# Output projection, gate logits and row statistics moved from a stage of their own into the attention loop of a ViT layer with top-1 experts

## What was changed

- The output projection runs inside the attention's loop: from pass 2 on, each pass of group g does two of the 19 tiles; the pass behind the last group does four, and three follow behind the loop.
- h and the bias are no longer added by TensorE but by VectorE (`add_bo`, `add_rows`). The statistics are taken there too.
- The gate's logits have columns of their own: the projection has 264 columns, 8 of them Wo times the gate. The part of the logits that comes from h is computed in stage 1 from `xn_hi` and `xn_lo` (`gate_cols`, with the gate's weights padded to 128 output rows, in 512 columns at a time), brought back to tokens once (`gate_prep`), and held in `h_tok`'s columns 256 to 263. The mean and the reciprocal deviation are applied to all logits at once behind the last tile.
- `outT` lies over `xn_hi`. Experts 6, 2 and 5 are loaded during the attention, 3, 4, 7 and then the bias b2 behind the last tile; the wait for b2 is in stage 4's first tile.

The diff, cut (a line of "..." marks what is left out; the removed functions `residual` and `stats` are in the kernel above, and of memory layout only little is shown):

```diff
...
+
+        CST = 16 * 7
+        XG = 4 * P
+        WO_T = WEMB + WQKV
...
+        LAST = 2 * NG
         W2S = KD * FF + (KF - KS) * D
         HB = KP // 2
...
-            sp.wait_ge(S.out_ready, NG)
-            for e in range(2, 6):
-                load_expert(e, S.wff_in)
-            for c in range(5):
-                i, n = 4 * c, min(4, NT - 4 * c)
+            sp.wait_ge(S.woT_mm, 1)
+            sp.wait_ge(S.w_split, 5)
+            load_expert(6, S.wff_in)
+
+            def save_rows(i, n):
                 sp.wait_ge(S.h2_kept, i + n)
                 sp.dma_start(rows_d[i * P:(i + n) * P, 0:D].rearrange("(i p) d -> p i d", p=P),
-                             h_tok[:, i:i + n, :]).then_inc(S.h2_saved, 16)
-            sp.wait_ge(S.g_ready, NT)
+                             h_tok[:, i:i + n, 0:D]).then_inc(S.h2_saved, 16)
+            for c in range(IN_LOOP // 4):
+                save_rows(4 * c, 4)
+            sp.wait_ge(S.k_mm, NG)
+            load_expert(2, S.wff_in)
+            sp.wait_ge(S.s_mm, NG)
+            sp.wait_ge(S.fk_mm, NG)
+            load_expert(5, S.wff_in)
+            save_rows(IN_LOOP, LAST - IN_LOOP)
+            save_rows(LAST, NT - LAST)
+            load_expert(3, S.wff_in)
+            sp.wait_ge(S.h2_rstd, 1)
             sp.dma_start(rows_d[:, D:].rearrange("(i p) d -> p i d", p=P), mr[:]).then_inc(S.mr_saved, 16)
+            for e in (4, 7):
+                load_expert(e, S.wff_in)
             sp.dma_start(b2_bc[:], b2[None].broadcast_to([P, NE, D])).then_inc(S.bias_in, 16)
-            sp.wait_ge(S.logits_mm, NT)
-            for e in range(6, NE):
-                load_expert(e, S.wff_in)
...
             nc.gpsimd.memset(vt[0][:, :, :, N:], 0.0).then_inc(S.tail_zero, 1)
+            pool.wait_ge(S.gprep_mm, 1)
             nc.gpsimd.memset(outT[:, :, T:], 0.0).then_inc(S.tail_zero, 1)
...
+                if not isinstance(i, int) or i >= 2:
+                    for n in range(2 if inside(g, NG) else 4):
+                        low_out(2 * (i - 2) + n, 2 * p + n if n < 2 else 2 * (1 - p) + n - 2)
+            pipeline(pool, NG, 1, split_sums, 4)
+            for t in range(LAST, NT):
+                low_out(t, t % 4)
...
+                if p % 4 == 0 and (not isinstance(i, int) or i >= 8):
+                    xg_out(i - 8, 4 * P)
+
+            def xg_out(first, cols):
+                act.wait_ge(S.xg_mm, (first + 4) // 4)
+                nc.scalar.copy(xg[0:NE, bass.ds(first * P, cols)], bk(6)[0:NE, 0:cols]).then_inc(S.xg_out, 1)
+            pipeline(act, NT, 3, body, 8, 4)
+            xg_out(16, (NT - 16) * P)
+            act.wait_ge(S.woT_mm, 1)
+            nc.scalar.copy(woT[:].rearrange("p k d -> p (k d)"), bk(7)).then_inc(S.woT_ready, 1)
...
+            def high_out(t, q):
+                after(act, S.wo_mm, t - 3)
+                nc.scalar.copy(oh[q][:], outT[:, :, bass.ds(t * P, P)]).then_inc(S.oh_ready, 1)
+
+            def keep_stats(t, q):
+                act.wait_ge(S.h2_mv, t + 1)
+                nc.scalar.copy(mr[:, bass.ds(t, 1), :].rearrange("p a s -> p (a s)"), mvt[q][:]).then_inc(S.mr_kept, 1)
+
             def attend(i, p):
                 g, h = i, i - 1
...
                     proj(g, S.k_mm, 1, k_hi, S.k_hi_ready, s_k, S.sk_ready, 1, S.fk_mm)
                 if inside(h, NG):
                     pairs(h, (2, 3))
+                if not isinstance(i, int) or i >= 3:
+                    for n in range(2):
+                        keep_stats(2 * (i - 3) + n, n)
+                if not isinstance(i, int) or i >= 2:
+                    for n in range(2 if inside(g, NG) else 4):
+                        high_out(2 * (i - 2) + n, 2 * p + n if n < 2 else 2 * (1 - p) + n - 2)
+                if isinstance(g, int) and g == 0:
+                    act.wait_ge(S.gprep_mm, 1)
+                    nc.scalar.copy(wo_hi[:, :, D:], bk(7)[:, 0:KD * NE].rearrange("p (k e) -> p k e", k=KD)).then_inc(S.wog_hi, 1)
                 if inside(g, NG):
...
-
-
...
+
             act.wait_ge(S.tail_zero, 2)
-            residual(2, 2)
             act.wait_ge(S.out_ready, NG)
-            pipeline(act, NT, 3, residual, 4, 4, start=3)
-            act.wait_ge(S.rt, 3)
+            for t in range(LAST, NT):
+                high_out(t, t % 4)
+            for t in range(IN_LOOP, NT):
+                keep_stats(t, t % 2)
+            act.wait_ge(S.mr_kept, NT)
+            nc.scalar.activation(std2[:], mr[:, :, 1], ACT.Sqrt, bias=eps_n[:, 0:1], scale=1.0 + RMS_EPS).then_inc(S.h2_std, 1)
+            act.wait_ge(S.rt, RT_EXP)
             nc.scalar.activation(rt2[:], rt1[:], ACT.Exp).then_inc(S.rt_act, 1)
...
+            def gate_prep():
+                dve.wait_ge(S.cst_in, CST)
+                V.memset(g_hi[:].bitcast(F32), 0.0)
+                V.memset(g_lo[:].bitcast(F32), 0.0)
+                V.tensor_tensor(gate_rms[:, :, 0, :], gate_sb, rms_c[:, :, None].broadcast_to([P, KD, NE]), ALU.mult).then_inc(S.g_done, 1)
+                dve.wait_ge(S.g_done, 1)
+                V.tensor_copy(g_hi[:, :, 0:NE], gate_rms[:, :, 0, :])
+                V.tensor_tensor(gate_rms[:, :, 1, :], gate_rms[:, :, 0, :], bo_c[:, :, None].broadcast_to([P, KD, NE]),
+                                ALU.mult).then_inc(S.g_done, 1)
+                dve.wait_ge(S.g_done, 2)
+                V.tensor_tensor(g_lo[:, :, 0:NE], gate_rms[:, :, 0, :], g_hi[:, :, 0:NE].bitcast(F32), ALU.subtract).then_inc(S.g_split, 1)
+
             def body(i, p):
                 j = i - 1
+                if isinstance(i, int) and i == 3:
+                    gate_prep()
                 if inside(j, NT):
...
             pipeline(dve, NT, 3, lambda i, p: body(i, p % 2), 4, 4)
 
             V.tensor_scalar(blk[:], mask, -0.5 / HD, None, ALU.mult).then_inc(S.blk_done, 1)
-            V.tensor_tensor(gate_rms[:], gate_sb, rms_c[:, :, None].broadcast_to([P, KD, NE]), ALU.mult).then_inc(S.gate_done, 1)
-
             V.tensor_copy(upper_r[:], upper)
             V.tensor_copy(ones_r[:], ones)
-            V.memset(bo_split[:].bitcast(F32), 0.0).then_inc(S.bo_hi, 1)
-            dve.wait_ge(S.bo_hi, 1)
-            V.tensor_copy(bo_split[0:1, :], bo_raw[0:1, :])
-            V.tensor_copy(bo_tmp[64:65, :], bo_raw[64:65, :]).then_inc(S.bo_hi, 1)
-            dve.wait_ge(S.bo_hi, 2)
-            V.tensor_tensor(bo_split[64:65, :], bo_raw[64:65, :], bo_tmp[64:65, :].bitcast(F32),
-                            ALU.subtract).then_inc(S.bo_ready, 1)
...
 
+            def gate_rows():
+                dve.wait_ge(S.gprep_mm, 1)
+                dve.wait_ge(S.std_ready, NT)
+                h_gate = h_tok[:, :, D:]
+                V.tensor_tensor(h_gate, bk(6)[:, 0:NT * NE].rearrange("p (i e) -> p i e", e=NE),
+                                std[:, :, None].broadcast_to([P, NT, NE]), ALU.mult)
+                V.tensor_copy(bo_bc[:, D:], bk(6)[:, GSUM + NE:GSUM + 2 * NE])
+                V.tensor_copy(g_sum[:], bk(6)[:, GSUM:GSUM + NE]).then_inc(S.gprep_read, 1)
+                dve.wait_ge(S.gprep_read, 1)
+                V.tensor_tensor(hg_mean[:], mean1[:, :, None].broadcast_to([P, NT, NE]),
+                                g_sum[:, None, :].broadcast_to([P, NT, NE]), ALU.mult).then_inc(S.gprep_read, 1)
+                dve.wait_ge(S.wog_hi, 1)
+                V.tensor_tensor(wo_lo[:, :, D:], bk(7)[:, 0:KD * NE].rearrange("p (k e) -> p k e", k=KD),
+                                wo_hi[:, :, D:].bitcast(F32), ALU.subtract)
+                dve.wait_ge(S.gprep_read, 2)
+                V.tensor_tensor(h_gate, h_gate, hg_mean[:], ALU.add).then_inc(S.hg_done, 1)
+
+            def recip(h, m):
+                dve.wait_ge(S.s_copied, h + 1)
+                V.reciprocal(s_sb[:, m, :], s_sb[:, m, :]).then_inc(S.z_ready, 1)
+
+            def add_bo(tiles):
+                dve.wait_ge(S.hg_done, 1)
+                for i in tiles:
+                    V.tensor_tensor(h_tok[:, i, :], h_tok[:, i, :], bo_bc[:], ALU.add).then_inc(S.h_bo, 1)
+
+            def add_rows(t, b):
+                dve.wait_ge(S.wo_mm, t + 1)
+                if isinstance(t, int):
+                    dve.wait_ge(S.h_bo, min(t + 1, NT))
+                else:
+                    dve.wait_ge(S.h_bo, NT)
+                    dve.wait_ge(S.mr_kept, t - 1)
+                h = h_tok[:, bass.ds(t, 1), :].rearrange("p a d -> p (a d)")
+                V.tensor_tensor(h, h, bk(b)[:, 0:DE], ALU.add).then_inc(S.h2_kept, 1)
+
+            def stats(t, q):
+                if isinstance(t, int):
+                    after(dve, S.mr_kept, t - 1)
+                settle(dve, S.h2_kept, t + 1, S.h_bo, NT)
...
+                V.bn_stats(bn[q][:], h_tok[:, bass.ds(t, 1), 0:D].rearrange("p a d -> p (a d)")).then_inc(S.h2_bn, 1)
+                settle(dve, S.h2_bn, t + 1, S.cst_in, CST)
+                V.bn_aggr(mvt[q][:], bn[q][:]).then_inc(S.h2_mv, 1)
+
             def attend(i, p):
                 g, h = i, i - 1
```

(157 more changed lines are left out.)

134 lines of the change are left out of this document (34 added, 100 removed).

## What the kernel has to compute

```python
def reference(x, ...):                        # x: 64 images 3x96x96 -> 64 x 37 tokens of 256
    h = _L0_tok_ref(x, ...)                   # patches @ W.T + b, class token, positions
    h = h + _L0_attn_ref(_layernorm(h), ...)
    h = h + _L0_ffn_ref(_layernorm(h), ...)
    return h
# attention, 16 heads of 16:
#   q, k, v = split_heads(x @ W.T + b);  q', k' = exp((t/4) @ R - 0.5*|t/4|^2)
    kv = jnp.einsum('bhnd,bhne->bhde', k_prime, v)
    z = 1.0 / (jnp.sum(q_prime, axis=-1) + 1e-08)
    out = jnp.einsum('bhnd,bhde,bhn->bhne', q_prime, kv, z)
    return out @ Wo.T + bo
# experts, 8 of 256 -> 1024 -> 256:
    xn = x * jax.lax.rsqrt(ms + EPS) * rms_w
    logits = jnp.einsum('btd,ed->bte', xn, gate_w)
    top1_idx, top1_score = argmax, max of softmax(logits)
    # ye = silu(xn @ W1[e] + b1[e]) @ W2[e] + b2[e] for each token's expert e, times top1_score
```

## Where the time went without the edit

| | us |
|---|---|
| time, median of 3 | 467.69 (467.68 to 468.88) |
| the profiled execution | 470.36, its span 468.6 |
| TensorE busy | 420.7 (90%) |
| VectorE, ScalarE, GpSimd busy | 308.5, 243.2, 232.0 |
| granted TensorE clock, mean of the span | 0.94 |

### One profiled run, no edit

The page is one execution under the profiler, slowest core; times in us unless marked ns, Lnnn a source line. Parts: engine busy times, 40 slices in busy tenths (PEclk is TensorE's granted clock), DMA queues, the critical chain, the costliest instruction groups (busy, mean ns, idle before and its releaser), DMA issues.

```text
span 468.6 us, 10308 instructions
## 1 busy us (share of the span) xinstructions
PE 420.7 (90%) x3255; PEld 401.9 (86%) x3256; DVE 308.5 (66%) x560; ACT 243.2 (52%) x443; POOL 232.0 (50%) x328
## 2 busy tenths in 40 slices
PE   4999979999999999899994368999999999999992
PEld 4899968999999999788994357999999999999981
DVE  2777893575557457425666728778887877878860
ACT  4555654455345345315553047667666766766640
POOL 5677825352353335102340335576666667667632
PEclk9999998999999999956997559999999999999997
DMA  7765227000000000009956920111101110111100
GB/s 246 251 217 166 71 85 274 1 1 0 2 0 0 0 0 0 1 5 365 373 155 82 376 62 11 44 36 34 43 31 34 36 45 29 34 42 30 23 1 0
DMA packets 22297, 37.56 MB, mean 80 GB/s; under 512 B 4957, under 2 KB 15731, under 8 KB 22020
## 3 DMA queue, kind: packets, MB, share of 16 engines
q1 hardware_dynamic: 19780, 31.44, 20.9%
q0 software_dynamic: 2496, 5.87, 4.5%
HBM read 32.36 MB, written 5.92 MB: 82 GB/s over the span
## 4 chain that ended last, share of the span: by engine, by line
PE 64%; issue 12%; DVE 10%; POOL 5%; DMA 3%; ACT 3%; SPq 1%; DVEq 1%; POOLq 0%; ACTq 0%
PE bank L914 60%; DMA tab_add<-tok_b 1%; PE bank L1127 1%; POOL sq_lo L401 1%; DVE g_tok L748 1%; PE bank L1040 1%; ACT s_k L507 1%; PE bank L968 1%; DMA out<-o_sb,si 1%; PE bank L1008 1%; DVE q_lo L688 1%; POOL payload L414 1%; ACT qp L557 1%; POOL qs_hi L391 1%; DMA row<-rows_scratch,gi 1%
## 5 line engine op out<-in xcount | busy, mean ns | idle before, releaser
L914 PE MATMUL bank<-xT,w_s 128*128 128x128 f32 x832 | 99.1, 279 | 0.0
L914 PEld LDWEIGHTS bank<-xT,w_s 128*128 128x128 f32 x832 | 97.3, 196 | 0.0
L451 POOL TENSOR_TENSOR act_lo<-act_f,act_hi 128x640 fp32r<-128x640 f32 x26 | 40.3, 1549 | 51.1 <-ACT act_hi L594 36.5
L878 DVE TENSOR_TENSOR act_f<-bank,b_c 128x1024 f32<-128x1024 f32 x26 | 31.8, 1224 | 26.9 <-PE bank L914 26.9
L377 POOL TENSOR_TENSOR x_lo<-x_raw,x_hi 128x384 fp32r<-128x384 f32 x38 | 39.5, 1059 | 16.6 <-ACT x_hi L473 14.6
L914 PE MATMUL bank<-wemb_hi,x_lo 128*128 128x256 f32 x114 | 35.2, 309 | 7.3 <-POOL x_lo L377 7.2
L914 PE MATMUL bank<-w_hi,act_lo 128*128 128x256 f32 x130 | 41.6, 320 | 0.0
L914 PE MATMUL bank<-wff,act_f 128*128 x156 | 38.2, 381 | 1.2 <-DVE o_sb L893 0.7
L591 ACT ACTIVATE act_f<-act_f 128x1024 f32<-128x1024 f32 x26 | 27.6, 1062 | 21.3 <-DVE act_f L878 21.3
L882 DVE TENSOR_TENSOR w_lo<-wff,w_hi 128x1280 fp32r<-128x1280 f32 x26 | 38.5, 1481 | 0.0
L586 ACT COPY w_s<-wff 128x1024 f32 x26 | 27.1, 1041 | 19.6 <-DMA wff<-W 19.6
(11 more groups left out here) (205 smaller groups left out, 1190.3 us busy)
## 6 DMA issues: line engine op xcount, KB each, us to landing
wff<-W SPq DMA_DIRECT2D x16, 1024.0 KB, 11.9
x_raw<-xin SPq DMA_DIRECT2D x19, 448.0 KB, 3.9
rows_scratch<-h_tok SPq DMA_DIRECT2D x4, 512.0 KB, 7.8
w_raw<-w_all SPq DMA_DIRECT2D x1, 1024.0 KB, 6.0
b_bc<-b SPq DMA_DIRECT2D x1, 1024.0 KB, 9.6
w_raw<-w_all SPq DMA_DIRECT2D x2, 384.0 KB, 4.1
row<-rows_scratch,gi POOLq DMA_INDIRECT x26, 2.9
out<-o_sb,si POOLq DMA_INDIRECT x26, 2.5
```

The source lines that it names most:

```text
L451: nc.gpsimd.tensor_tensor(act_lo[p][:], act_f[p][:, KF - KS:, :], act_hi[p][:].bitcast(F32), ALU.subtract).then_inc(S.act_lo_ready, 1)
L878: V.tensor_tensor(act_f[p][:], bank[p][:].rearrange("p a (b t) -> p (a b) t", t=P), b1_c[:, bass.ds(e, 1), :].rearrange("p a k -> p (a k)" ...
L914: return nc.tensor.matmul(o, lhsT, rhs, start=first, stop=last, skip_group_check=True)
```

## Measured

New time over old: 0.974, so faster.

The changed kernel takes 456.46 us (median; 456.03 to 458.25), the kernel before beside it 468.28 us: a ratio of 0.974 (95% interval 0.968 to 0.980). That lies inside the forecast of 445 to 461 us and 3.5 us above its middle. The profiled execution took 456.74 us, its span is 454.9 us.

What follows compares the result with a forecast made beforehand. TensorE was taken to bound the kernel on both sides of the change, with a stage of latency between attention and router. The terms summed as 467.7 - 34 + 10.7 + 8.7 = 453 us, range 445 to 461.

Steps and rivals of the forecast that it cites:

- The stage that goes: Between the attention's last division and the router: a 42.9 us stage of latency shrinks to an estimated 9 us, gain 34 us.
- Work given back in the loop: In the attention's loop: products of 12 tiles of 6 x 264 columns cost 8.7 us, plus 2 us of waits.
- 2 us of waits: In the attention's loop: 2 us added for waits on the sums that free the banks.
- Gate columns in stage 1: In stage 1: 19 x 128 x 6 columns cost 6.7 us, as TensorE has no idle time; copies and transposition 2 us.
- 2 us for copies: Ahead of the first q split: copies of the gate's columns and the transposition of Wo cost 2 us.
- The pass behind the last group: At the attention's end: four tiles instead of two, but the sums of h and bias are gone, so even.
- From the router's maximum to stage 4: Router's length stays: 6 MB of experts start some 3 us ahead instead of 4 MB at it; even, plus or minus 3 us.

## Afterwards

### Why the prediction was right, and where its steps missed

The changed kernel took 456.46 us (0.974 of before, 0.968 to 0.980) against a forecast of 453 us, 445 to 461. The stage that was forecast to go did go: the 42.9 us between the attention's last division and the router's first instruction, its maximum over the logits, shrank to 9.1 us, and 19.5 us were given back ahead of it. But that stage was not idle time, as the forecast had it. TensorE was busy for 39.4 of its 42.9 us, and by the trace the main cause of the gain is that the change takes work from TensorE, some 1.2 of 1.93 us a tile, and hides what VectorE now does instead in the attention's loop. And one term was forecast as even that is not, and without it the change would have brought a third of what it did.

**The stage that goes: right in size, wrong in what filled it.** Forecast was a "stage of latency" worth 34 us, measured 33.8 us. The kernel before, in that stage (stretch, its length, busy us of PE, PEld, DVE, ACT and POOL, granted clock, DMA share, GB/s), and TensorE's instructions for one tile at full clock:

```profile
208.71:251.61 42.90, 39.44 (x267) 36.61 (x267) 25.68 (x96) 23.17 (x75) 12.44 (x16) 0.89 0.77 254
```

```profile
229.41 0.38 PE L1040 MATMUL bank<-cst,g_tok 128*128 128x128 f32 x2
229.63 0.51 PE L914 MATMUL bank<-gate_rms,gT 128*128 128x8 f32 x4
...
230.32 0.47 PE L914 MATMUL bank<-bo_split,ones_r 128*128 128x256 f32 x1
230.63 0.28 PE L914 MATMUL bank<-wo_hi,ol 128*128 128x256 f32 x1
```

From 229.41 to 230.63 us TensorE transposes the normalised copy, multiplies it with the gate and adds h and the bias; only then come the six products of the projection, 0.12 us apart, so that a tile keeps TensorE for 1.93 us. In the stage's first half the granted clock was also lower (0.78 from 208.7 to 230 us). After the change a tile costs TensorE 0.72 us in the loop and its gate columns 6.2 / 19 = 0.33 us in stage 1. Over 19 tiles that is an estimated 19 x (1.93 - 1.05) = 16.7 us less work of TensorE, of the size of the 13.7 us by which the span fell.

With all 19 tiles behind the loop, but in the new form, the stage took 27.5 us and the kernel 463.9 us. A tile was done there every 1.07 us, at VectorE's pace, where before the tiles were 1.6 to 2.8 us apart, and this saves 15.4 us of the stage. Another 18.3 us go by hiding 16 tiles in the attention, and the kernel then falls by 7.5 us, since the attention pays for them. No run takes away TensorE's work and the links of the tile's chain one by one, so how the 15.4 us divide between the two was not measured; TensorE stood idle for 3.5 us of the old stage.

**Work given back in the loop: right in sum.** Forecast 8.7 us of products for 12 tiles and 2 us of waits. A steady pass grew from 16.4 to 17.85 us, 1.43 us for two tiles of 6 x 264 columns, so 8.6 us for six passes. From the first to the last exponential of q, which holds five of them, the loop grew by 10.0 us: 7.1 us in those five and 2.9 us in the first two passes, for which nothing was forecast by name. Of these, 0.9 us lie in the second pass, where VectorE adds the bias to h, five tiles at a time (3.5 us on the chain of waits ahead of the second mask). The other 2.0 us lie in the first (13.5 to 15.5 us), and go with the clock: it was granted at 0.50 from 80 to 88 us. Where it came back earlier (0.86 on average from 82 to 90 us, with all tiles behind the loop) the first pass took 14.2 us, and where it stayed down (0.50, with expert 7 loaded late) 16.05 us. Why it comes back at different times was not found.

**Gate columns in stage 1: right.** Forecast 6.7 us, because TensorE was busy 46.9 of 48 us there, and 2 us for copies. The last normalised tile was written 6.2 us later (65.59 to 71.77), and the first exponential of q 9.5 us later, so what stands between them took 3.3 us more where 2 us were forecast. With two thirds of the columns' products left out that tile came 4.4 us earlier and the kernel took 453.5 us. So the gate's 8 outputs, padded to 128 rows, cost about 6 us of a TensorE that had next to no room.

**The pass behind the last group: "even", and this step failed.** The forecast weighed two more tiles against dropped sums of h and bias, and passed over the order of VectorE's work in that pass, though it was in the diff. Before, two reciprocals of 2 us each stood ahead of the mask that TensorE's next products need. TensorE was busy 0.61 of 2.35 us, and the granted clock was 0.51, the lower of the two levels (1.2 GHz), for the 11.35 us that follow. The change puts each reciprocal behind its mask, and the clock stays at 1.00 (2.4 GHz) to the attention's end. The pass shrank by 3.3 us although it does two more tiles, and the two that the last full pass now ends with fall into the same stretch. Putting only the new order into the kernel before gave 464.1 us against 469.0 us (0.991, 0.988 to 0.995), the pass 18.1 us instead of 24.5 us. Undoing only the new order in the changed kernel gave 464.5 us, 8.1 us more, the pass 27.7 us instead of 21.2 us with 0.50 and 0.55 granted in it. The order is not the only thing that holds the clock: with the new order and no tiles in the pass it took 18.0 us, and the granted clock was 0.65 in its last 5.7 us. By the run that undoes it, the change less its two moved reciprocals is worth 0.9%, and the whole 2.6%. The Trainium skill, page "TensorE: Matmul & The Clock Gate", section "What's actually happening", has it that the default state is throttled and activity releases it. The traces agree with that rule: 1.00 granted in full passes, half behind the gap, and full again without it.

**From the router's maximum to stage 4: "even, plus or minus 3 us", and it was 3.9 us longer.** The size was missed, and for a reason that the forecast only half saw. It asked when the last expert would be in. That was so at 258.39 us, 24.3 us behind the maximum, and the first gathered row was put to use at 258.58 us, so the two came together. The row's request went out 17.65 us behind the maximum (17.46 us before), but the row took 6.9 us instead of 3.2 us, for the loads of experts 4 and 7 and of b2 were running: the DMA share was 1.05 to the end, and 0.56 before, where the loads ran out. Starting stage 4 without waiting for experts 4 and 7 left the row at 6.8 us and 24.4 us behind the maximum, so the row alone holds stage 4 as long. Asking in addition for expert 7 only behind the first two gathered rows brought it to 3.9 us and 21.6 us, and the kernel to 452.5 us (0.964, 0.960 to 0.969; its interval and that of the changed kernel meet at the edge). The Trainium skill, page "DMA: Bandwidth & Descriptors", section "Issuing engines are not separate DMA queues", says that transfers started by different engines run on the same 16 DMA engines and interleave. The two runs agree: 6.8 us with loads beside the gather to its end, 3.9 us where they ran out halfway.

**What partly cancelled.** The two missed steps are -3.3 us and +3.9 us in the profiled spans, so the sum held (-14.6 forecast, -13.7 measured) better than its terms. That is luck, and it hid the order of two VectorE instructions, without which two thirds of the gain are gone. The 34 us did not test the forecast's mechanism either: they were read off the length of a stage, which goes whatever filled it.

**Still open.** The two reciprocals are worth 8.1 us in the changed kernel and 4.9 us in the one before, by the medians. The pass itself changed by nearly the same, 6.5 us and 6.4 us; 1.2 us of the difference lie in the three tiles behind the attention, and the rest was not taken apart. How far the gain in the old stage is TensorE's work and how far its chain is open as well.

### What to carry to other kernels

Before a stage is called one of latency, look at how busy the engine is in it that bounds the rest: here TensorE was busy 39.4 of 42.9 us, and the change took work off it. Then ask two questions apart: what the stage's pace would be with less work per tile, and what the loop pays to hide it; here the stage lost 33.8 us and the kernel 13.7 us. In the drain pass of a software pipeline an engine's order that was free in the steady state can open a gap, and here the gap cost TensorE's clock for the work behind it (24.5 us instead of 18.1 us for the pass): let what TensorE waits for go first. Bulk loads that nobody needs yet should not be in flight when the first small gather of the next stage is; here they made it 6.9 us instead of 3.2 to 3.9 us.

### What the runs showed of the hardware that was not expected

- The gap cost less than the clock behind it: TensorE busy 0.61 of 2.35 us was followed by 11.35 us at 0.51 granted, while the changed kernel's stretch with 5.20 of 7.00 us busy kept 1.00. TensorE's longest single wait in the gap before the fall was 1.7 us.
- A gather of one 128-row tile took 3.2 us where the loads beside it ran out (DMA share 0.56 over that time), and 6.9 us beside 1 MB loads on another queue (1.05).
- In one execution of the kernel that waits later for two experts, a single attention pass took 20.4 us at 0.83 granted, with TensorE busy 19.75 us of it, where the same pass took 17.25 us in the changed kernel. No cause was found in the trace.
